# A four-layer graph network on one core: how gcn_first takes in its own rows, where b2 is added, paired layer norm constants, and shorter stage orders

### What does this kernel compute?

```python
def _L0_gnn_ref(x, edge_index, W1, b1, W2, b2):
    def gcn_layer(x, edge_index, W, b, num_nodes):
        # src, dst: the edges and, once more, one loop per node
        deg = jax.ops.segment_sum(jnp.ones_like(dst, dtype=x.dtype), dst, num_segments=num_nodes)
        dinv = jnp.where(deg > 0, jax.lax.rsqrt(deg), 0.0)
        norm = dinv[src] * dinv[dst]
        h = x @ W
        msg = h[src] * norm[:, None]
        out = jax.ops.segment_sum(msg, dst, num_segments=num_nodes)
        return out + b
    h = jax.nn.relu(gcn_layer(x, edge_index, W1, b1, NUM_NODES))
    return gcn_layer(h, edge_index, W2, b2, NUM_NODES)

def _L3_gnn_ref(x, edge_index, W_neigh, b_neigh, W_self, b_self):
    neigh = jax.ops.segment_sum(x[src], dst, num_segments=x.shape[0])
    return (neigh @ W_neigh.T + b_neigh) + (x @ W_self.T + b_self)

x = _layernorm(x + _L0_gnn_ref(...))
x = _layernorm(x + _L1_gnn_ref(...))
x = _layernorm(x + _L2_gnn_ref(...))
x = _layernorm(x + _L3_gnn_ref(...))
```

### What was edited?

In gcn_first the four fp32 matmuls that added the group's own rows into the sums are gone. TensorE transposes the own rows into a PSUM bank of their own (6 and 7), ScalarE copies them to SBUF, and VectorE adds them, scaled, to the sums in one pass and multiplies by the row of degrees in a second one. The two relu banks are now single. The addition of b2 leaves gcn_first and becomes a second VectorE pass in gcn_second. The layer norm of gcn_second goes by a new class: statistics of two groups lie in one tile, mean and variance are put together from the even and odd halves by tensor operations on 8 columns instead of eight aggregate instructions, and root, reciprocal and shift are done once for two groups. In gcn_second and combine the lags are smaller and the order within a step is another.

```diff
--- before.py
+++ after.py
@@ -232,6 +232,7 @@
     id_own = sb("id_own", [P, P])
     bn_acc = sb("bn_acc", [P, T + BLK - 1, 6])
     bn_mv = sb("bn_mv", [P, 2])
+    ln_eps = sb("ln_eps", [P, 1])
     bn_a = sb("bn_a", [P, 1])
     bn_c = sb("bn_c", [P, 1])
 
@@ -562,6 +563,7 @@
                 dve.memset(s_t[:, 0:LEAD], 0.0)
                 dve.memset(start[:, :], 0.0)
                 dve.memset(cum[:, 0:1, :], 256.0)
+                dve.memset(ln_eps[:, :], LN_EPS)
                 then(dve.memset(ones[:, :], 1.0))
                 dve.wait_ge(made, MADE)
                 dve.tensor_copy(iota[:, :], idxi[:, :])
@@ -958,6 +960,70 @@
                                       bias=self.shift[q.u][:, b:b + 1], scale=self.rstd[q.u][:, b:b + 1])
             last.then_inc(self.applied, 1)
 
+    class PairedLayerNorm:
+
+
+        def __init__(self, ph):
+            self.stats = ph.pair("ln_stats", [P, 2 * BLK, 6])
+            self.total, self.apart, self.square, self.spread, self.std, self.rstd, self.shift = (
+                ph.pair(f"ln_{n}", [P, 2 * BLK])
+                for n in ("total", "apart", "square", "spread", "std", "rstd", "shift"))
+            self.link = ph.sem("ln_link")
+            self.link2 = ph.sem("ln_link2")
+            self.varied = ph.sem("ln_varied")
+            self.rooted = ph.sem("ln_rooted")
+            self.scaled = ph.sem("ln_scaled")
+            self.applied = ph.sem("ln_applied")
+
+        def take_stats(self, dve, q, z):
+            for b in range(BLK):
+                last = dve.bn_stats(self.stats[q.r // 2][:, q.u * BLK + b, :], z[:, b * D:(b + 1) * D])
+            if q.u == 0:
+                return
+            two = q.r // 2
+            last.then_inc(self.link, 1)
+            wait_for(dve, self.link, q.n * 3 + 1)
+            even, odd = self.stats[two][:, :, 1], self.stats[two][:, :, 4]
+            dve.tensor_tensor(self.apart[two][:, :], even, odd, ALU.subtract)
+            dve.tensor_tensor(self.total[two][:, :], even, odd, ALU.add)
+            dve.tensor_tensor(self.spread[two][:, :], self.stats[two][:, :, 2], self.stats[two][:, :, 5], ALU.add)\
+               .then_inc(self.link, 1)
+            dve.wait_ge(self.link, q.n * 3 + 2)
+            dve.tensor_tensor(self.square[two][:, :], self.apart[two][:, :], self.apart[two][:, :], ALU.mult)\
+               .then_inc(self.link, 1)
+            dve.wait_ge(self.link, q.n * 3 + 3)
+            dve.scalar_tensor_tensor(out=self.spread[two][:, :], in0=self.square[two][:, :], scalar=D / 4,
+                                     in1=self.spread[two][:, :], op0=ALU.mult, op1=ALU.add)\
+               .then_inc(self.varied, 1)
+
+        def root(self, act, q):
+            if q.u == 1:
+                act.wait_ge(self.varied, q.n + 1)
+                act.activation(self.std[q.r // 2][:, :], self.spread[q.r // 2][:, :], ACT.Sqrt,
+                               bias=ln_eps[:, 0:1], scale=1.0 / D).then_inc(self.rooted, 1)
+
+        def invert(self, dve, q):
+            if q.u == 0:
+                return
+            two = q.r // 2
+            dve.wait_ge(self.rooted, q.n + 1)
+            if not is_first(q.t, 4):
+                dve.wait_ge(self.applied, q.t - 3)
+            dve.reciprocal(self.rstd[two][:, :], self.std[two][:, :]).then_inc(self.link2, 1)
+            dve.wait_ge(self.link2, q.n + 1)
+            dve.scalar_tensor_tensor(out=self.shift[two][:, :], in0=self.total[two][:, :], scalar=-0.5,
+                                     in1=self.rstd[two][:, :], op0=ALU.mult, op1=ALU.mult)\
+               .then_inc(self.scaled, 1)
+
+        def normalise(self, act, q, to, z):
+            act.wait_ge(self.scaled, q.n + 1)
+            two = q.r // 2
+            for b in range(BLK):
+                i = q.u * BLK + b
+                last = act.activation(to[:, b * D:(b + 1) * D], z[:, b * D:(b + 1) * D], ACT.Identity,
+                                      bias=self.shift[two][:, i:i + 1], scale=self.rstd[two][:, i:i + 1])
+            last.then_inc(self.applied, 1)
+
     def load(sp, q, to, what, loaded, free=None, slots=2):
 
         if free is not None and not (isinstance(q.t, int) and q.t < slots):
@@ -1296,6 +1362,7 @@
             ph = Phase(ctx, "g1")
             e = EdgeRows(ph, t_x0, D, split=True)
             own_rows, xin = ph.pair("own", [P, GRP]), ph.pair("x", [P, GRP])
+            own_t = ph.pair("own_t", [P, GRP], n=4)
             scale_row = ph.pair("scale", [P, GRP])
             agg = ph.pair("agg", [P, GRP])
             hid = ph.pair("hid", [P, 2, GRP])
@@ -1303,6 +1370,7 @@
             loaded, loaded_x, loaded_s = ph.sems("loaded"), ph.sems("loaded_x"), ph.sems("loaded_s")
             agged, relued, scaled, rested = ph.sem("agged"), ph.sem("relued"), ph.sem("scaled"), ph.sem("rested")
             hidden, lowered, link = ph.sem("hidden"), ph.sem("lowered"), ph.sem("link")
+            owned, turned = ph.sem("owned"), ph.sem("turned")
             st_h, st_r = ph.sems("stored_h"), ph.sems("stored_r")
             block = ctx.enter_context(nc.Block())
 
@@ -1315,7 +1383,7 @@
 
 
                 over_groups(sp, [
-                    (0, lambda q: load(sp, q, own_rows[q.u][:, :], own_group(t_x0, q.t), loaded[q.u], e.summed)),
+                    (0, lambda q: load(sp, q, own_rows[q.u][:, :], own_group(t_x0, q.t), loaded[q.u], owned)),
                     (1, lambda q: load(sp, q, scale_row[q.u][:, :], row_of(dinv_d, q.t), loaded_s[q.u], agged)),
                     (6, lambda q: load_x(sp, q, xin, loaded_x, rested)),
                     (7, lambda q: store(sp, q, group_of(t_h0[0:NPAD, :], q.t), hout[q.u][:, :], scaled, st_h)),
@@ -1326,22 +1394,25 @@
             def _(pe):
                 def sums(q):
                     e.fetched(pe, q)
+                    if not is_first(q.t):
+                        pe.wait_ge(agged, q.t - 1)
+                    e.sum_by_feature(pe, q, [bank[q.u]]).then_inc(e.summed, 1)
+
+                def flip(q):
                     pe.wait_ge(loaded[q.u], q.n * 16 + 16)
                     if not is_first(q.t):
-                        pe.wait_ge(agged, q.t - 1)
-                    e.sum_by_feature(pe, q, [bank[q.u]], close=False)
+                        pe.wait_ge(turned, q.t - 1)
                     for b in range(BLK):
-                        last = pe.matmul(nodes(bank[q.u])[:, b, :], own_rows[q.u][:, b * D:(b + 1) * D],
-                                         id_own1[:, :], start=False, stop=(b == BLK - 1),
-                                         skip_group_check=True)
-                    last.then_inc(e.summed, 1)
+                        last = pe.transpose(bank[6 + q.u][:, b * P:(b + 1) * P],
+                                            own_rows[q.u][:, b * D:(b + 1) * D], ident[:, :])
+                    last.then_inc(owned, 1)
 
                 def up(q):
                     pe.wait_ge(agged, q.t + 1)
-                    if not is_first(q.t):
-                        pe.wait_ge(relued, q.t - 1)
+                    if not (isinstance(q.t, int) and q.t < 1):
+                        pe.wait_ge(relued, q.t)
                     for h in range(2):
-                        last = pe.matmul(bank[2 + 4 * q.u + h][:, :], w1_s[:, h * P:(h + 1) * P], agg[q.u][:, :],
+                        last = pe.matmul(bank[2 + h][:, :], w1_s[:, h * P:(h + 1) * P], agg[q.u][:, :],
                                          start=True, stop=True)
                     last.then_inc(hidden, 1)
 
@@ -1356,16 +1427,22 @@
                                              start=(h == 0), stop=(h == 1), skip_group_check=True)
                     last.then_inc(lowered, 1)
 
-                over_groups(pe, [(1, sums), (5, down), (3, up)])
+                over_groups(pe, [(1, sums), (5, down), (3, up), (0, flip)])
 
             @block.scalar
             def _(act):
+                def turn(q):
+                    act.wait_ge(owned, q.t + 1)
+                    if not is_first(q.t, 4):
+                        act.wait_ge(agged, q.t - 3)
+                    act.activation(own_t[q.r][:, :], bank[6 + q.u][:, :], ACT.Copy).then_inc(turned, 1)
+
                 def relu(q):
                     act.wait_ge(hidden, q.t + 1)
                     if not is_first(q.t):
                         act.wait_ge(lowered, q.t - 1)
                     for h in range(2):
-                        last = act.activation(hid[q.u][:, h, :], bank[2 + 4 * q.u + h][:, :], ACT.Relu,
+                        last = act.activation(hid[q.u][:, h, :], bank[2 + h][:, :], ACT.Relu,
                                               bias=b1_c[:, h:h + 1])
                     last.then_inc(relued, 1)
 
@@ -1380,16 +1457,20 @@
                                               scale=col(dinv_n, q.t * BLK + b))
                     last.then_inc(scaled, 1)
 
-                over_groups(act, [(4, relu), (6, scale), (0, lambda q: e.take_hi(act, q))])
```

(63 more changed lines are left out.)

### Where does the old version spend its time?

How to read it: one execution, slowest core, us unless ns; L and a number is a source line. 1 busy time by engine, 2 the same in 40 slices (tenths; PEclk the granted TensorE clock), 3 DMA queues, 4 the chain that set the end, 5 groups by cost and what they waited for, 6 DMA issues and landing times. The chain is left out here.

```text
span 5527.1 us, 107663 instructions
## 1 busy us (share of the span) xinstructions
PE 4833.4 (87%) x28685; PEld 3861.5 (70%) x28685; DVE 3842.1 (70%) x11930; ACT 2711.7 (49%) x6605; POOL 3016.8 (55%) x2962
## 2 busy tenths in 40 slices
PE   4499996666799989999999998888799999787887
PEld 4488885555688867777777775777566666676877
DVE  8567775776688855555555554788678888785766
ACT  2644444655433322222222222777677777573555
POOL 0177765777677743333433332777466665007776
PEclk9999997777899989999999998999999999998999
DMA  4889994554577754444444443788877666794554
GB/s 153 273 246 274 273 271 142 151 148 145 179 238 237 235 171 156 151 149 148 154 153 152 146 152 96 222 243 245 244 227 223 218 221 208 250 313 131 151 151 142
DMA packets 551179, 1075.25 MB, mean 195 GB/s; under 512 B 110995, under 2 KB 118202, under 8 KB 547962
## 3 DMA queue, kind: packets, MB, share of 16 engines
q1 hardware_dynamic: 451194, 854.46, 46.4%
q0 software_dynamic: 99840, 219.14, 16.1%
HBM read 712.24 MB, written 360.98 MB: 194 GB/s over the span
## 5 line engine op out<-in xcount | busy, mean ns | idle before, releaser
L841 POOL DMA_INDIRECT s_rows<-t_h,s_index x416 | 523.9, 1259 | 833.9 <-DVE s_index L834 732.9
L841 POOL DMA_INDIRECT g_rows<-t_x,g_index x416 | 426.8, 1026 | 382.3 <-issue 361.1
L841 POOL DMA_INDIRECT cb_rows<-t_x,cb_index x416 | 395.4, 950 | 432.0 <-DVE cb_index L834 309.8
L841 POOL DMA_INDIRECT at_rows<-t_m,at_index x416 | 434.5, 1044 | 301.1 <-DVE at_index L834 191.0
L841 POOL DMA_INDIRECT s_rows<-t_v,s_index x416 | 407.1, 979 | 211.5 <-issue 125.9
L841 POOL DMA_INDIRECT s_rows<-t_x,s_index x416 | 420.7, 1011 | 152.4 <-issue 118.2
L841 POOL DMA_INDIRECT g_rows<-t_h,g_index x416 | 402.3, 967 | 171.2 <-issue 124.4
L905 PE MATMUL bank<-s_onehot,s_hi 128*128 128x80 f32 (+9 forms) x1758 | 437.5, 289 | 48.8 <-DVE s_lo L876 27.3
L1724 DVE TENSOR_TENSOR s_rout<-bank,s_x 128x512 f32<-128x512 f32 x98 | 67.8, 692 | 586.9 <-PE bank L1668 586.9
L905 PE MATMUL bank<-g_onehot,g_rows 128*128 128x80 f32 (+9 forms) x1172 | 298.5, 420 | 195.0 <-DMA g_rows<-t_h,g_index 184.5
L905 PE MATMUL bank<-s_onehot,s_lo 128*128 128x80 f32 (+9 forms) x1758 | 432.0, 286 | 0.0
(11 more groups left out here) (335 smaller groups left out, 13286.1 us busy)
## 6 DMA issues: line engine op xcount, KB each, us to landing
s_scale<-inv_d SPq DMA_DIRECT2D x196, 256.0 KB
t_h<-s_hout SPq DMA_DIRECT2D x98, 512.0 KB
s_own<-t_h SPq DMA_DIRECT2D x98, 512.0 KB
t_m<-s_mout SPq DMA_DIRECT2D x98, 264.0 KB
at_own<-t_m SPq DMA_DIRECT2D x98, 264.0 KB
t_x<-so_x SPq DMA_DIRECT2D x98, 256.0 KB, 4.5
g_own<-t_x SPq DMA_DIRECT2D x98, 256.0 KB
g_scale<-dinv_d SPq DMA_DIRECT2D x98, 256.0 KB
```

The costliest lines, as they stand in the source:

```text
L841: pool.indirect_dma_start(out=self.rows[:, self.ring(q) + k, :], out_offset=None, in_=self.table[0:NPAD, :], in_offset=bass.IndirectOffset ...
```

### What were the times without the change?

| | us | share of the span |
|---|---|---|
| median of three runs | 5524.07 | |
| the profiled execution's own time | 5528.89 | |
| span of the profiled execution | 5527.1 | |
| TensorE matmul busy | 4833.4 | 87% |
| TensorE weight load busy | 3861.5 | 70% |
| VectorE busy | 3842.1 | 70% |
| GpSimd busy | 3016.8 | 55% |
| ScalarE busy | 2711.7 | 49% |

### What happened to the run time?

The kernel needs nearly the same time, 0.42% less.

The changed kernel takes 5499.9 us (median of 5 runs, 5495.7 to 5507.65) against 5525.59 us (median of 5, 5515.52 to 5529.74): the ratio is 0.9958, with a 95% interval of 0.9946 to 0.997, so the gain is small (0.4%) but clear of noise. The profiled execution took 5507.65 us, with a span of 5505.9.

A forecast was written before the change was run, and what follows sets the result against it. It took TensorE, then the gathers' pace, to bound gcn_first, and GpSimd gcn_second. 22 us gained there, less 6 for b2, plus 8 from drains, made 24 us less: 5500 us, range 5468 to 5530.

The forecast's parts named there:

- The step on TensorE: gcn_first: own rows cost four transposes instead of eight passes, saving 40 us of TensorE; half counted, 20 to 24 us.
- The step on VectorE: gcn_first: VectorE gains one pass and loses the b2 pass; no time was counted for this.
- The price of b2 in gcn_second: gcn_second: the added b2 pass reads SBUF twice and lengthens gathers, charged as 416 times 15 ns, 6 us.
- The drains: Work after the last gathers of combine and gcn_second: shorter orders save 4 us in each.
- That the paired class does less VectorE work: gcn_second: it runs at GpSimd's pace, 79 gathers in 100 us, so fewer layer norm instructions on VectorE are worth nothing.
- The way to a slower kernel: gcn_first keeps its pace, limited by gathers and DMA; gcn_second's gathers stretch 40 ns each; about 5542 us; slower 0.11.

### Why the prediction of 5500 us came out at the right time, and where its steps missed

The forecast was 5500 us, 24 us below the kernel before; the kernel took 5499.9, 0.9958 of it (0.9946 to 0.997). The total is right, but partly by luck, since misses on both sides cancelled. In the two profiled executions gcn_first gave 28.5 us where 22 were counted, and combine's drain 5.5 where 4 were; gcn_second's drain gave 0.4 where 4 were counted, b2's pass there cost 7.9 where 6 were, and everything else took 5.3, which leaves 21.2 us; the medians are 25.7 apart. (A drain is what a stage still has to do after its last gather.)

**The main cause.** The gain comes from gcn_first, which had two limits within a few per cent of each other: TensorE, and the length of GpSimd's own gathers. The change moves both: transposes take passes off TensorE, and without b2's pass on VectorE gathers are shorter. Eight kernels with all four combinations of its two parts show it (us from the first gather of gcn_first to the end of its last; several numbers in a field are kernels with the same code in this stage; the last line has the changed kernel and one with layer norm unpaired in gcn_second):

| own rows | b2 | gathers | gap to gcn_second |
|---|---|---|---|
| four fp32 matmuls | in gcn_first | 560.8, 558.3 | 44.7, 46.2 |
| four fp32 matmuls | in gcn_second | 556.5 | 44.4 |
| transposed | in gcn_first | 556.1, 559.2, 557.0 | 35.3, 34.9, 37.3 |
| transposed | in gcn_second | 543.2, 537.3 | 33.7, 32.8 |

Against 559.6, the mean of the first line, either part alone brings the pace 2 to 3 us (556.5, and 557.4 in the mean); together they bring 16 to 22. (Equal code spreads by 2 to 6 us here, so a single part's 2 to 3 us are hardly clear of it.) With the matmuls kept, TensorE was busy for 100 of 100 us and GpSimd waited 44.5 us for indices, though its gathers had shrunk to 973 ns. In all five kernels with transposes GpSimd stood idle in the stage for the same 126.5 us, 0.30 us between one gather and the next and as much as in gcn_second of all eight kernels, so there the length of its gathers alone sets the time: 1033 to 1040 ns with b2's pass kept, 1002 and 988 without. In the kernel before the idle time was 133.9 us, with the matmuls put back 151.6 (556.5 - 404.9). So the 17.5 us of pace are 10.1 us of shorter gathers and 7.4 us of waiting less. The DMA engines were not the limit: they moved 283 GB/s in the changed stage, 272 before. In whole times: b2 moved but the own matmuls put back, 5531.7 us; transposed but b2 put back, 5512.9; both, 5499.9.

**The step on TensorE: right in kind, incomplete.** The forecast took four passes, 0.41 us, per group off TensorE, let the pace of the gathers cap what arrives and counted 20 to 24 us for the stage. The stage gave 28.5, of which 17.5 in the pace and 11.0 in the gap behind it. The gap was not counted at all. It comes from the transposes, with b2's pass or without (44 to 46 us with the matmuls, 33 to 37 without): the stage ended with work still queued for TensorE, which was busy for 34.1 us of the gap before and for 23.6 after. After the last gather 22 high-half sum matmuls were left in the kernel before and with the matmuls put back, and 10 in the changed kernel and with b2 put back. These are the rows of that gap before and after the change, TensorE's busy time first in each (columns: stretch, PE, PEld, DVE, ACT, POOL):

```profile
816.00:860.60 44.60, 34.09 (x230) 27.76 (x228) 26.62 (x75) 19.68 (x53) 0.01 (x1) 0.94 0.67 215
...
L905 PE MATMUL bank<-g_onehot,g_hi 128*128 128x80 f32 (+9 forms) x22 | 6.8, 347 | 0.0
```

```profile
802.60:836.30 33.70, 23.57 (x149) 18.12 (x148) 17.07 (x55) 15.82 (x43) 0.04 (x1) 0.94 0.70 237
...
L907 PE MATMUL bank<-g_onehot,g_hi 128*128 128x80 f32 (+8 forms) x10 | 2.6, 291 | 0.9 <-issue 0.9
```

**The step on VectorE missed.** It said of gcn_first that VectorE "gains one pass and loses the b2 pass", and took that for a draw. The two are not equal for the gathers. Losing b2's pass shortened them from 1033 to 1002 ns with the transposes in place, and from 1026 to 973 ns with the matmuls in place; gaining the transposed rows' pass lengthened them by 7 to 29 ns (1026 to 1033, 973 to 1002). The pass lost was the condition of the gain: with it kept, gathers needed 556 to 561 us, transposes or not. The forecast charged such a price to gcn_second and did not credit it to gcn_first; that is the flaw. How the pass does it in gcn_first is not shown. With b2's pass kept beside the transposes 92 gathers took over 1.1 us, in the changed kernel 40. All 92 overlapped some VectorE pass over two SBUF operands, but only 24 overlapped b2's own, and most of the shorter gathers (245 of 324) overlapped such a pass too.

**The price of b2 in gcn_second: right in kind, a little low.** The forecast was 6 us, the profile says 7.9 (528.8 to 536.7), and 6.3 us came back when b2 was moved back (530.4). Two more kernels with the pass there gathered in 539.8 and 539.2 us, three more without it in 528.9 to 529.6, so the price was up to 11 us. Here the overlap is plain. In gcn_second of the changed kernel 103 gathers overlapped b2's pass, and 46 of them took over 1.1 us; of the other 313 one did. One of them, and the passes beside it, in the timelines of GpSimd and VectorE:

```profile
1002.68 0.94 POOL L843 DMA_INDIRECT g_rows<-t_h,g_index  x1 [0.30 <-issue]
1003.93 1.42 POOL L843 DMA_INDIRECT g_rows<-t_h,g_index  x1 [0.30 <-issue]
```

```profile
1003.84 0.69 DVE L1568 TENSOR_TENSOR g_z<-g_scaled,g_rest 128x512 f32<-128x512 f32 x1 [1.70 <-ACT g_scaled L1549]
1004.56 0.69 DVE L1571 TENSOR_TENSOR g_z<-g_z,b_r 128x512 f32<-128x512 f32 x1
```

In combine of the changed kernel, whose b3 pass reads one operand from PSUM, no gather was that long. The Trainium skill, "GPSIMD Engine Reference", section Specifications, says that GpSimd shares its SBUF interfaces with VectorE and that instructions with two SBUF inputs contend for them; by that rule, these traces agree, at 19 ns per gather for one added pass in each group.

**The drains: one right, one missed.** The forecast was 4 us for each. Combine's tail fell from 25.0 to 19.4 us, and was 25.1 again with the old lags; over all eight kernels it was 23.6 to 25.1 us with the old lags and 19.4 to 21.7 with the new ones. The gap behind gcn_second only went from 26.0 to 25.6: the step in which ScalarE applies the layer norm came only one step earlier (lag 8 to 7) with paired layer norm, and ScalarE still had 30 instructions of 0.49 us to do after the last gather, against 32. With the layer norm unpaired and lag 5, 24 were left and the gap was 23.3 us, in a single run. That the paired class does less VectorE work was worth nothing, as forecast: gcn_second issued 79 gathers in 100 us before and after.

**A risk that the range didn't hold.** The transposes alone, put into the kernel before, measured 5565.3 us, 40 us slower, because they happened to push an untouched loop, that of sage_third, to a bad place in VectorE's program. With 40 spare memsets in front, the same kernel took 5516.0. The kernel before, with nothing but 49 spare memsets added, took 5577.3 instead of 5527.6. The change as it was measured moved that loop from place 2858 to 2799 and was spared; nothing in the forecast looked at it. The way to a slower kernel that the forecast did name, gathers and DMA as the true limit of gcn_first and 40 ns more for each gather of gcn_second, did not come: those gathers grew by 19 ns. (416 times 40 ns on 5524 us are 5541, a microsecond under the 5542 given.)

**What stays open.** The stretch before the first gather was 4.2 us longer and the untouched stages between gcn_second and combine 2.0 us. That first stretch took 255 to 262 us over the eight kernels, and equal gcn_first code differed by 6 us, so neither is taken for an effect. Why b2's pass costs gcn_first 13 to 22 us beside the transposes and gcn_second only 6 to 11 was not separated.

### What carries over to other kernels?

Where two engines limit a stage within a few per cent, relieving one of them measures next to nothing (2 to 3 us of pace here), and the second relief seems to do it all: read the pace from the last wait of each engine, and count the drain behind the stage as a term of its own, since an engine that is full can end the stage with a queue. Where GpSimd's gathers set the pace, a VectorE pass over two SBUF operands was paid in longer gathers (19 to 53 ns each), so such a pass belongs in a stage that something else limits. Split a stage's time into the gathers' own length and the idle time between them, and it shows which of the two an edit moved. Before judging a variant by its time, check the stages that it didn't touch: here a loop of 283 instructions, moved by 48, cost more than the whole change gave.

### What did the runs show of the hardware that was not expected?

The place of a loop in an engine's program cost 50 us of 5526 here. sage_third's VectorE loop, 283 instructions, ran undisturbed from places 2751, 2799, 2858 and 2946, and at 2906, 2907 and 2909 it stood still for 4.5 to 6.7 us at one instruction, eight times in all, and each time for another 0.9 to 2.4 us some 2 to 4 us later. By `over_groups` this loop has nine turns, so eight jumps back to its start. The fetching queue moved 40 or 41 packets more over the program (88 to 90 against 129 or 130). That the place decides was forecast and shown both ways: 49 spare instructions brought the stalls into the kernel before, and 40 took them away from the kernel with the transposes alone. The stage's gathers took 530 to 535 us at the good places and 563 to 566 at the bad ones, and the gap behind them 51 to 53 us against 67 to 70. The Trainium skill, "Runtime: NRT & Kernel Launch", section Instruction fetch mechanics, gives most engines an instruction memory of two 16 KiB blocks of 256 instructions each, and says that a taken branch to a target outside these two stalls for its fetch. An estimate from that page: a loop of 283 instructions stays in two blocks unless it starts on one of the last 26 places of a block. With that estimate the runs agree: the bad places lie within 4 of each other, and the nearest good ones are 48 below and 37 above. No run here shows where the blocks begin.
